# Four-layer graph block: aggregations and attention scores as three products of rounded high and low parts, score rows turned from a column, single q, k and v buffers, and another instruction order

## What was changed

`aggregate3` replaces `aggregate` in `hop1`, `hop2` and `agg1`; `adj3` of layer 3 keeps the float32 form. Its operands are made by new parts: `a_high0/1` and `u_high` (ScalarE), `a_low0/1`, `g_low`, `y_low`, `u_low` (VectorE). The scores become three products of parts of q and k; `q_low` and `k_low` are new on VectorE. `k_out` and `v_out` move from VectorE to ScalarE, and so does the leaky step of layer 1 (`t_max` becomes `t_pre`). `si` and `s1` become four transposes of a broadcast column. q, k and v have one buffer instead of two, and waits for their readers go back one graph instead of two. ORDER is another list throughout.

```diff
+            def aggregate3(part, high, low, filled_high, filled_low):
+                name, i, g = part
+                to = take(part)[0]
+                width = high.shape[-1]
+                for j in range(NT):
...
+                    pe.matmul(to[:, 0:width], alpha_high[:, j, i * P:(i + 1) * P], high[:, j, :],
+                              start=(j == 0), stop=False)
+                for j in range(NT):
...
+                    pe.matmul(to[:, 0:D], alpha_high[:, j, i * P:(i + 1) * P], low[:, j, 0:D], start=False, stop=False)
+                    last = pe.matmul(to[:, 0:width], alpha_low[:, j, i * P:(i + 1) * P], high[:, j, :],
+                                     start=False, stop=(j == NT - 1))
+                last.then_inc(done[name], 1)
+
+            def row_of(part, columns_of):
+                name, _, g = part
+                to = take(part)[0]
+                for i in range(NT):
+                    last = pe.transpose(to[:, i * P:(i + 1) * P], columns_of[:, i:i + 1].to_broadcast([P, P]), ident[:, :])
+                last.then_inc(done[name], 1)
...
-                    product3(take(part)[0][:, :], columns(w_si, 0, P), all_nodes(0), "right", g, 0, True)\
-                        .then_inc(done["si"], 1)
+                    pe.wait_ge(done["g_bias"], at("g_bias", NT - 1, g))
+                    row_of(part, s_i)
...
-                    aggregate(part, alpha, gg[:, :, D:2 * D + 1], ("g_copy", "alpha0"))
+                    aggregate3(part, value_high, value_low, ("g_copy", "a_high0"), ("g_low", "a_low0"))
...
-                    aggregate(part, alpha, u, ("mix1",))
+                    aggregate3(part, u_high, u_low, ("u_high",), ("u_low",))
...
-                    product3(take(part)[0][:, :], columns(w_s1, 0, P), all_nodes(1), "right", g, 1, True)\
-                        .then_inc(done["s1"], 1)
+                    pe.wait_ge(done["y_copy"], at("y_copy", NT - 1, g))
+                    row_of(part, s8)
...
-                    aggregate(part, alpha, gg[:, :, D:2 * D + 1], ("y_copy", "alpha1"))
+                    aggregate3(part, value_high, value_low, ("y_copy", "a_high1"), ("y_low", "a_low1"))
...
-                    for head in range(HG):
-                        mine = slice(head * HD, (head + 1) * HD)
-                        last = pe.matmul(to[head][:, :], q[par][mine, c, r * P:(r + 1) * P], k[par][mine, c, :],
-                                         start=True, stop=True)
+                    for n, (a, b) in enumerate(((0, 0), (0, 1), (1, 0))):
+                        for head in range(HG):
+                            mine = slice(head * HD, (head + 1) * HD)
+                            last = pe.matmul(to[head][:, :], q[a][mine, c, r * P:(r + 1) * P], k[b][mine, c, :],
+                                             start=(n == 0), stop=(n == 2))
...
+                elif name in ("a_high0", "a_high1"):
+                    product = "alpha" + name[-1]
+                    act.wait_ge(done[product], at(product, i, g))
+                    act.copy(alpha_high[:, i, :], alpha[:, i, :]).then_inc(done[name], 1)
...
+                elif name == "t_pre":
+                    act.wait_ge(done["t_tanh"], at("t_tanh", i, g))
+                    act.activation(alpha[:, i, :], alpha[:, i, :], ACT.Prelu, alpha=0.1).then_inc(done["t_pre"], 1)
...
-                    act.wait_ge(done["score"], at("score", NT * i + NT - 1, g - 2))
+                    act.wait_ge(done["score"], at("score", NT * i + NT - 1, g - 1))
...
+                elif name in ("a_low0", "a_low1"):
+                    high = "a_high" + name[-1]
+                    dve.wait_ge(done[high], at(high, i, g))
+                    dve.tensor_tensor(alpha_low[:, i, :], alpha[:, i, :], alpha_high[:, i, :].bitcast(F32), ALU.subtract)\
+                        .then_inc(done[name], 1)
...
+                elif name in ("q_low", "k_low"):
...
+                    dve.scalar_tensor_tensor(out=high[1][:, i, :], in0=bank[b][:, :], scalar=bias_qk[:, m, i:i + 1],
+                                             in1=high[0][:, i, :].bitcast(F32), op0=ALU.add, op1=ALU.subtract)\
+                        .then_inc(done[name], 1)
```

More of the change, by code:

```diff
@@ L51 @@
[L51 to L75, removed]
@@ L81 @@
[L81 to L84, removed]
+    stats0:0:1 turn_adj:2:1 high2:1:2 low2:1:2 mix3:2:3 adj_copy:0:1 x3:0:3 var0:0:1 adj_copy:1:1 rstd0:0:1
+    stats0:1:1 var0:1:1 qk:0:2 stats0:2:1 stats0:3:1 x3:1:3 var0:2:1 rstd0:1:1 var0:3:1 deg:0:1 qk:1:2
@@ new lines @@
+    adj_copy:2:1 x3:2:3 rstd0:2:1 qk:2:2 q_out:0:2 mix3:3:3 norm0:0:1 norm0:1:1 norm0:2:1 q_low:0:2 turn_adj:3:1
+    k_out:0:2 rstd0:3:1 k_low:0:2 norm0:3:1 turn_h0:0:1 score:0:2 turn_h0:1:1 turn_h0:2:1 q_out:1:2 deg:1:1
+    q_low:1:2 mask:0:2 adj_copy:3:1 mask:1:2 x_bias:0:2 turn_h0:3:1 high0:0:1 negate:0:2 v:0:2 negate:1:2
+    high0:1:1 low0:0:1 low0:1:1 exp:0:2 mask:2:2 v:1:2 negate:2:2 mask:3:2 inverse:0:2 v_out:0:2 score:1:2
+    exp:1:2 negate:3:2 scale:0:2 v_out:1:2 g_c:0:1 exp:2:2 mask:4:2 qk:3:2 inverse:1:2 exp:3:2 negate:4:2
@@ new lines @@
+    mask:5:2 negate:5:2 exp:4:2 inverse:2:2 exp:5:2 turn:0:2 k_out:1:2 mask:6:2 g_c:1:1 g_bias:0:1 p_copy:0:2
+    mask:7:2 inverse:3:2 scale:1:2 negate:6:2 scale:2:2 turn:1:2 inverse:4:2 score:2:2 k_low:1:2 scale:3:2
+    turn:2:2 g_bias:1:1 mask:8:2 mask:9:2 g_c:2:1 negate:7:2 g_c:3:1 g_bias:2:1 g_bias:3:1 p_copy:1:2 exp:6:2
+    turn:3:2 scale:4:2 inverse:5:2 negate:8:2 p_copy:2:2 mask:10:2 mask:11:2 exp:7:2 negate:9:2 exp:8:2
+    scale:5:2 si:0:1 turn:4:2 inverse:6:2 scale:6:2 deg:2:1 exp:9:2 p_copy:3:2 inverse:7:2 score:3:2 scale:7:2
@@ new lines @@
+    mask:12:2 si_copy:0:1 p_copy:4:2 e_pre:0:1 g_ab:0:1 turn:5:2 e_pre:1:1 e_exp:0:1 turn:6:2 alpha0:0:1
+    e_exp:1:1 inverse:8:2 g_copy:0:1 e_pre:2:1 alpha0:1:1 g_ab:1:1 a_high0:0:1 p_copy:5:2 e_pre:3:1 inverse:9:2
+    negate:10:2 g_low:0:1 g_ab:2:1 mask:13:2 turn:7:2 a_low0:0:1 p_copy:6:2 e_exp:2:1 scale:8:2 g_copy:1:1
+    mask:14:2 e_exp:3:1 mask:15:2 alpha0:2:1 g_copy:2:1 g_ab:3:1 negate:11:2 a_high0:1:1 negate:12:2 p_copy:7:2
+    a_high0:2:1 negate:13:2 turn:8:2 negate:14:2 g_low:1:1 x_bias:1:2 alpha0:3:1 g_low:2:1 score:4:2 negate:15:2
@@ new lines @@
+    a_high0:3:1 g_copy:3:1 a_low0:1:1 scale:9:2 exp:10:2 a_low0:2:1 a_low0:3:1 g_low:3:1 inverse:10:2 exp:11:2
+    p_copy:8:2 exp:12:2 scale:10:2 turn:9:2 inverse:11:2 mask:16:2 weight:0:2 mask:17:2 scale:11:2 p_copy:9:2
+    exp:13:2 negate:16:2 negate:17:2 inverse:12:2 hop1:0:1 turn:10:2 hop1:1:1 mask:18:2 inverse:13:2 exp:14:2
+    deg:3:1 ctx:0:2 exp:15:2 scale:12:2 turn:11:2 hop1:2:1 sum1:0:1 mask:19:2 inverse:14:2 scale:13:2 inv1:0:1
+    sum1:1:1 inverse:15:2 mix1:0:1 turn:12:2 turn:13:2 inv1:1:1 exp:16:2 negate:18:2 exp:17:2 scale:14:2
@@ new lines @@
+    turn:14:2 hop1:3:1 inverse:16:2 scale:15:2 sum1:2:1 inverse:17:2 u_high:0:1 p_copy:10:2 u_low:0:1 inv1:2:1
+    mix1:1:1 mix1:2:1 sum1:3:1 p_copy:11:2 inv1:3:1 p_copy:12:2 p_copy:13:2 p_copy:14:2 turn:15:2 score:5:2
+    p_copy:15:2 u_high:1:1 scale:16:2 mix1:3:1 mask:20:2 turn:16:2 u_low:1:1 exp:18:2 mask:21:2 scale:17:2
+    p_copy:16:2 mask:22:2 inverse:18:2 negate:19:2 negate:20:2 u_high:2:1 u_high:3:1 scale:18:2 turn:17:2
+    mask:23:2 p_copy:17:2 u_low:2:1 exp:19:2 u_low:3:1 negate:21:2 exp:20:2 inverse:19:2 negate:22:2 x_bias:2:2
@@ new lines @@
+    weight:1:2 scale:19:2 score:6:2 negate:23:2 exp:21:2 turn:18:2 mask:24:2 mask:25:2 inverse:20:2 x_bias:3:2
+    hop2:0:1 inverse:21:2 mix2:0:1 ctx:1:2 turn:19:2 hop2:1:1 exp:22:2 mask:26:2 negate:24:2 scale:20:2
+    scale:21:2 negate:25:2 inverse:22:2 scale:22:2 exp:23:2 p_copy:18:2 p_copy:19:2 x1:0:1 turn:20:2 stats1:0:1
+    hop2:2:1 turn:21:2 inverse:23:2 exp:24:2 mask:27:2 negate:26:2 exp:25:2 mix2:1:1 exp:26:2 inverse:24:2
+    scale:23:2 p_copy:20:2 x1:1:1 inverse:25:2 scale:24:2 score:7:2 var1:0:1 turn:22:2 rstd1:0:1 p_copy:21:2
@@ new lines @@
+    stats1:1:1 mix2:2:1 x1:2:1 negate:27:2 p_copy:22:2 inverse:26:2 mask:28:2 var1:1:1 turn:23:2 hop2:3:1
+    scale:25:2 p_copy:23:2 scale:26:2 turn:24:2 exp:27:2 stats1:2:1 turn:25:2 mask:29:2 mask:30:2 mask:31:2
+    negate:28:2 inverse:27:2 mix2:3:1 rstd1:1:1 weight:2:2 turn:26:2 negate:29:2 p_copy:24:2 negate:30:2
+    exp:28:2 scale:27:2 negate:31:2 inverse:28:2 scale:28:2 exp:29:2 var1:2:1 inverse:29:2 exp:30:2 ctx:2:2
+    inverse:30:2 turn:27:2 x1:3:1 stats1:3:1 turn:28:2 exp:31:2 rstd1:2:1 p_copy:25:2 scale:29:2 out2:0:2
@@ new lines @@
+    scale:30:2 p_copy:26:2 turn:29:2 var1:3:1 inverse:31:2 scale:31:2 norm1:0:1 rstd1:3:1 p_copy:27:2 norm1:1:1
+    turn:30:2 turn:31:2 turn_h1:0:1 turn_h1:1:1 p_copy:28:2 norm1:2:1 norm1:3:1 p_copy:29:2 turn_h1:2:1
+    p_copy:30:2 turn_h1:3:1 p_copy:31:2 x_out2:0:2 high1:0:1 high1:1:1 low1:0:1 low1:1:1 weight:3:2 y:0:1
+    stats3:0:2 y:1:1 ctx:3:2 y_copy:0:1 var3:0:2 stats3:1:2 var3:1:2 dinv:0:2 y_copy:1:1 y:2:1 y_low:0:1
```

(158 more changed lines are left out.)

56 lines of the change are left out of this document (16 added, 40 removed).

## The program it belongs to

```python
# layer 0: attention weights from two scalars per node, two hops
sj, si = Xw @ aw[:d, 0], Xw @ aw[d:, 0]                # Xw = h @ Wv + bv
alpha = A * exp(leaky_relu(sj[:, None, :] + si[:, :, None] + ab, 0.2))
transition = alpha / (sum(alpha, -1) + 1e-12)
for k in range(3):
    H = H + Xk @ Wk[k] + bk[k]
    Xk = einsum('bij,bjd->bid', transition, Xk)
x = x + relu(H)
# layer 1
y = h @ w;  s = y @ a
A = tanh((s_i + s_j) / 8) * 8;  A = where(A >= 0, A, 0.1 * A)
A = exp(A) * A_shape;  A = A / sum(A, -1) * sum(A_shape, -1)
x = x + A @ h @ w
# layer 2: 8 heads of width 32
scores = einsum('bhqd,bhkd->bhqk', q, k) * SCALE * (adj + adj)
x = x + (softmax(scores) @ v) @ Wo.T + bo
# layer 3
x = x + relu(concat(h, (adj @ h) / max(deg, 1e-6)) @ W.T)
```

## Baseline

| | before |
|---|---|
| time, median of 3 runs | 1647.44 us (1647.42 to 1647.61) |
| the profiled execution: time, span | 1649.34 us, 1647.5 us |
| TensorE matmul busy | 1576.8 us, 96% of the span, 10716 instructions |
| TensorE weight load busy | 1230.8 us, 75% |
| VectorE busy | 1132.5 us, 69%, 3659 instructions |
| ScalarE busy | 1023.7 us, 62%, 2381 instructions |
| GpSimd busy | 701.9 us, 43% |
| share of TensorE in the chain that ended last | 87% |

### Its profile

How to read it: one execution, slowest core, us unless ns; L and a number is a source line. 1 busy time by engine, 2 the same in 40 slices (tenths; PEclk the granted TensorE clock), 3 DMA queues, 4 the chain that set the end, 5 groups by cost and what they waited for, 6 DMA issues and landing times.

```text
span 1647.5 us, 31562 instructions
## 1 busy us (share of the span) xinstructions
PE 1576.8 (96%) x10716; PEld 1230.8 (75%) x10716; DVE 1132.5 (69%) x3659; ACT 1023.7 (62%) x2381; POOL 701.9 (43%) x1607
## 2 busy tenths in 40 slices
PE   4799999999999999999999999999999999999987
PEld 3677878777787877878777787877878777787855
DVE  5576857768586676857768586676857768586663
ACT  2276593856748476593856748476583856648473
POOL 0055352544525355352544525355352534525362
PEclk9899999999999999999999999999999999999999
DMA  4000010000000000010000000000010000000000
GB/s 159 1 14 27 14 40 14 14 27 27 27 13 14 26 27 26 14 40 14 14 27 26 27 14 14 27 27 27 14 39 14 14 27 26 27 14 14 1 14 13
DMA packets 30190, 39.51 MB, mean 24 GB/s; under 512 B 2000, under 2 KB 21456, under 8 KB 30032
## 3 DMA queue, kind: packets, MB, share of 16 engines
q1 hardware_dynamic: 30032, 37.49, 6.9%
HBM read 29.10 MB, written 8.39 MB: 23 GB/s over the span
## 4 chain that ended last, share of the span: by engine, by line
PE 87%; DVE 5%; POOL 3%; ACT 2%; issue 2%; DMA 1%; SPq 0%; ACTq 0%; DVEq 0%; POOLq 0%
PE bank L385 27%; PE bank L365 24%; PE bank L467 14%; PE bank L478 7%; PE bank L460 6%; PE bank L489 4%; PE bank L398 3%; POOL rstd L649 2%; DVE ht L737 1%; POOL var_eps L645 1%; ACT ht L538 1%; PE bank L420 1%; DMA probs_t<-in_L_gnn_bk_dram 1%; ACT probs_t L608 0%; DVE g L775 0%
## 5 line engine op out<-in xcount | busy, mean ns | idle before, releaser
L664 POOL TENSOR_SCALAR scores<-scores,inverse 128x512 f32<-128x512 f32 x512 | 359.6, 708 | 165.6 <-DVE inverse L831 163.8
L826 DVE CUSTOM_DVE_ANT_0 scores<-bank,adj 128x512 f32<-128x512 f32 x512 | 334.1, 683 | 87.0 <-PE bank L460 85.7
L596 ACT ACTIVATE scores<-scores,minus_peak 128x512 f32<-128x512 f32 x512 | 369.4, 727 | 29.0 <-POOL minus_peak L659 28.9
L608 ACT COPY probs_t<-bank 128x512 f32<-128x512 f32 x512 | 280.4, 596 | 61.6 <-PE bank L467 61.5
L645 POOL TENSOR_SCALAR var_eps<-mean_var 128x1 f32<-128x1 f32 x256 | 67.0, 262 | 569.6 <-DVE mean_var L717 568.0
L467 PEld LDWEIGHTS bank<-ident,scores 128*128 128x128 f32 x2048 | 228.1, 140 | 93.4 <-issue 45.1
L467 PE MATMUL bank<-ident,scores 128*128 128x128 f32 x2048 | 277.5, 276 | 2.7 <-POOL scores L664 2.7
L385 PE MATMUL bank<-gg,alpha 128*128 128x257 f32 x1024 | 236.4, 383 | 3.3 <-DVE alpha L787 3.3
L385 PEld LDWEIGHTS bank<-gg,alpha 128*128 128x128 f32 x1024 | 190.8, 190 | 42.4 <-issue 16.7
L365 PE MATMUL bank<-wg,ht 128*128 128x258 f32 (+1 forms) x768 | 166.9, 354 | 13.5 <-DVE dmax L881 12.9
L538 ACT ACTIVATE ht<-bank 128x512 fp32r<-128x512 f32 x128 | 71.0, 593 | 173.5 <-PE bank L398 173.5
(11 more groups left out here) (110 smaller groups left out, 2456.0 us busy)
## 6 DMA issues: line engine op xcount, KB each, us to landing
adj<-in_adj_dram SPq DMA_DIRECT2D x16, 1024.0 KB, 5.2
x_raw<-in_x_dram SPq DMA_DIRECT2D x16, 512.0 KB, 3.9
out_dram<-x SPq DMA_DIRECT2D x16, 512.0 KB, 2.9
probs_t<-in_L_gnn_Wk_dram SPq DMA_DIRECT2D x4, 256.0 KB, 7.0
probs_t<-in_L_gnn_Wv_dram SPq DMA_DIRECT2D x2, 256.0 KB, 6.5
probs_t<-in_L_gnn_W_dram SPq DMA_DIRECT2D x1, 512.0 KB, 6.0
probs_t<-in_L_gnn_bk_dram SPq DMA_DIRECT2D x3, 128.0 KB, 7.5
probs_t<-in_L_gnn_aw_dram SPq DMA_DIRECT2D x1, 256.0 KB, 6.9
```

What stands on the lines that cost most here:

```text
L596: act.activation(scores[:, s, :], scores[:, s, :], ACT.Exp, bias=minus_peak[:, s:s + 1], accum_out=sums[:, s:s + 1]).then_inc(done["exp"], 1)
L608: act.copy(probs_t[:, unit % 2, head, :, half * P:(half + 1) * P], bank[b][:, :].rearrange("p (c n) -> p c n", n=P)).then_inc(done["p_copy ...
L664: pool.tensor_scalar(scores[:, s, :], scores[:, s, :], inverse[:, s:s + 1], 0.0, ALU.mult, ALU.add)\
L826: dve.tensor_tensor_reduce(scores[:, s, :], bank[b][:, :], adj[par][:, r, :], MASK_SCALE, LOWEST, ALU.mult, ALU.max, peak[:, s:s + 1]).the ...
```

## Measured

The edit saved 0.89% of the run time.

| | before | after |
|---|---|---|
| time, median | 1647.53 us (4 runs, 1647.42 to 1648.1) | 1633.14 us (4 runs, 1632.68 to 1633.69) |
| span of the profiled execution | 1647.5 us | 1631.3 us |
| mean granted clock of TensorE | 0.995 | 0.967 |
| TensorE matmul busy | 1576.8 us | 1507.4 us |
| VectorE, ScalarE busy | 1132.5, 1023.7 us | 1263.0, 1189.2 us |

The ratio after to before is 0.9911, 95% interval 0.9897 to 0.9925: 0.9% faster. TensorE lost 69 us of busy time, and the span fell by 16 us only.

A forecast was written before the change was run, and what follows sets the result against it. TensorE's own work was taken as the bound. Savings of 7.0 us per graph, 112 us in all, would give 1535 us; 16 us of added waits made it 1551 us, range 1520 to 1595 us.

The forecast's parts named there:

- The saved TensorE work: Aggregations, score rows and score products on TensorE together save 7.0 us per graph, 112 us in all.
- the aggregations: Twelve parts per graph, each 1.45 us as float32r products instead of 1.73 us, save 3.4 us per graph.
- the turned score rows: The two score rows, four transposes each, fall from 1.39 us to about 0.45 us, saving 1.9 us per graph.
- the scores: Eight score parts, three float32r passes for four, fall from 1.07 us to 0.75 to 0.96 us each.
- the forecast's way to a slower kernel: Float32r score products on 32 rows do not overlap between heads: 2.6 us per part, about 1740 us; slower 0.06.
- the 1 us of waits: Longer chain from alpha to its two parts to the product, and single q, k, v buffers: 16 us in all.
- busy 98.5 of 100 us: TensorE's load in a steady stretch at full clock, so whatever leaves TensorE shortens the span.

## Afterwards

### Why the prediction was wrong

I forecast 1551 us, 5.9% faster, with a range of 1520 to 1595; the kernel took 1633.1 us, 0.9% faster. The direction was right, the size was far off.

**The saved TensorE work: right, with two terms too large.** By the timelines, the aggregations save 3.0 us per graph (forecast 3.4), the turned score rows 2.0 (1.9), the scores 1.3 (forecast 1.7, within the 0.9 to 2.6 that I had given). Together 6.2 us instead of 7.0. With the aggregations alone put back to float32 products (of the high parts only), and all new work of the other engines kept, the kernel took 1686.8 us, 53.7 us more: that saving is real and reaches the end. The score products of the four heads do overlap: twelve of 512 columns take 0.90 us, 75 ns each, where a product of 512 columns on all 128 rows took 0.24 us (24 with layer 3's weights in 5.8 us). So the forecast's way to a slower kernel, score products that do not overlap, did not happen. Its price was also added up wrong: 12.5 us per graph more for the scores, less the 5.3 us saved elsewhere, makes about 1763 us, and 1779 with the 1 us of waits, not 1740. The Trainium skill says of small products that several can run at the same time in one array when each uses its own strip of it ("TensorE: Matmul & The Clock Gate", part 3). The trace agrees, here with float32r operands on 32 rows.

**The waits: this is the step that failed.** I read "busy 98.5 of 100 us" as a property of the kernel and added 1 us of waits per graph for the new chain from alpha to its two parts. Ahead of the aggregations, where that chain ends, TensorE does not wait in the steady part. The waits rose by 3.2 us per graph, from 1.5 to 4.7 us, and 3.95 us of the 4.7 stand in one place that the arithmetic change does not touch: between the output product of layer 2 and the first product of layer 3. The way there goes through VectorE, GpSimd and ScalarE, and the products start 5.4 us after the last transposes ahead of the waits. From the add to the turned high part it is no longer than before (5.5 us, was 6.0). In the kernel before, the order put 5.2 us of layer 0's second hop over it; the new order left 0.4 us. The diff replaced the whole order, and I did not ask of the new one what stood over the longest chains between engines.

**The clock: not in the sum at all.** The forecast counted every product at full clock. Behind this wait TensorE's granted clock is 0.50, 1.2 GHz instead of 2.4, in every graph, and the 24 products with layer 3's weights take 7.6 us instead of 5.8. With 28 transposes added per graph whose results are overwritten, which only keep TensorE working during the wait, the chain stayed as long, the products took 5.6 us and the kernel 1599.8 us: 33.3 us less by more work. The Trainium skill tells of this ("TensorE: Matmul & The Clock Gate", "HAM oscillation"): a loop whose wait in each pass is long enough falls back to the half rate each time and starts its next products cold. The trace agrees, once per graph, here behind three waits of 2.0 us and less.

**The main cause of the small gain, then,** is the new order around the end of layer 2: it turned 3.2 us per graph into a wait and cost 1.8 us more through the clock, 5.0 of the 6.2 us saved. With another order in this one place, the output product's second half ahead of three of the four parts of layer 1's projection and, with what follows on it, layer 3's high part earlier in ScalarE's queue, the kernel took 1609.6 us, 23.6 us less. Waits and clock gave back 2.4 us per graph there, and 0.7 us were lost again in the aggregations behind, which then came before their operands were ready. Against the forecast, the steady graph misses 2.2 us by the waits, 1.8 by the clock and 0.8 by the savings, with 0.2 us gained elsewhere: it is 1.4 us shorter instead of 6.0. That VectorE and ScalarE, now busy 80 and 77 us of 100, set the time is excluded by both ends: more TensorE work was added to the time in full, and the wait could be shortened by order alone. No order was run that covers the wait wholly, nor the old order with the new products, so how much of the 5.0 us an order can give back beyond what was measured stays open.

**The fill (the start, before the graphs overlap): a smaller miss.** The forecast put nothing there. The first product of layer 3 starts at 172.0 us instead of 161.0, and those 11 us stay in the span. Layer 1 of the first graph has nothing to hide behind: its score row now needs y of all four tiles, a copy, four transposes, three activations and the two parts of alpha. TensorE waits 6.5 and 1.5 us there, where it waited 2.1 and 1.2 us. The timeline of TensorE in the kernel after:

```profile
73.56 0.65 PE L428 MATMUL bank<-ident,s 128*128 128x128 f32 x4 [0.53 <-ACT value_high L616]
80.69 0.55 PE L413 MATMUL bank<-value_high,alpha_high 128*128 128x258 f32 x1 [6.47 <-ACT alpha_high L605]
82.77 1.60 PE L413 MATMUL bank<-value_high,alpha_high 128*128 128x258 f32 x3 [1.53 <-ACT alpha_high L605]
```

The span then adds up: 11.0 us later at the first product, 14 periods shorter by 1.38 us (19.4 us), the last one shorter by 6.6 us and the end by 1.2 us, 16.2 us in all. In the fill the clock is lower too: 0.67 on average from 67 to 97 us, where it was 0.85 in the stretch that answers to it (67 to 90.3 us), and the 24 products of layer 1's projection take 5.5 us instead of 3.5. By the first products of layer 2 (96.9 us, was 90.3) 6.6 of the 11 us are lost, the other 4.4 behind them. This was read from the trace and not tried.

### What to carry to other kernels

When a change brings a new order of instructions, the sum over the bounding engine's work is only a lower bound: take each chain that leaves that engine and comes back, and ask what work of other tiles stands over it in the new order. On TensorE such a wait can be paid twice, once as idle time and once by the lower clock behind it; here 4 us of wait cost 1.8 us more. To see which of the two it is, fill the wait with work that nobody reads: if the time falls, it was the clock.
